# Attention context in two banks, GpSimd's query work placed between VectorE's remainders, VectorE taking the queries' lower halves

## The chip, the cores and the metric

The kernel runs on the 8 cores of one Trainium2 chip, all with the same program and each on its own share: one half of the 1024 tokens of one of 4 batches. The metric is the device time of the slowest core in microseconds.

## The reference

Three steps with residuals, on x of 4 x 1024 x 256:

```python
x = x + 0.5 * ffn(layernorm(x))          # 704 hidden: silu(g) * u, ternary weights with scales
x = x + attention(layernorm(x))
x = x + 0.5 * ffn(layernorm(x))

# attention, 16 heads; a latent of 64 for keys and values
q = einsum(x, q_w)                        # per head 128 plain + 64 rotated
kv_lat, k_pe = split(einsum(x, kv_down_w))
kv = einsum(kv_ln, kv_up_w)               # k_nope (128) and v (128) per head
scores = einsum(query, key) * scale
ctx = einsum(softmax(scores), v)
out = einsum(ctx, out_w)
```

## The kernel before, in words

Everything is computed to nearly float32 precision by splitting each operand of a product into a high and a low half and adding three matrix products. The value part of attention uses a probability in float16 and its remainder in float16. The up-projections of keys and values are folded into the query and output weights, so that scores are a product of a 128-row query (64 of the latent, 64 rotated) with 128-row keys common to all heads.

Each core has 512 queries of 16 heads. They are cut into `NG` = 16 groups n: 256 queries of a pair of heads each, and each group into `HG` = 4 blocks b of 128 queries against 1024 keys. Block number i = 4n + b. Every engine has its own program, written out by hand in order, with semaphores between engines; nothing is scheduled automatically. `reach(engine, semaphore, value)` is a wait where the value is positive. In the loop over n and b:

- TensorE: `scores(n, b)` into one of two pairs of banks (`pre_bank`, `s_pair`); the query projection `project(n+3)` after the second scores; the transposed probabilities times values, `context(n-2, 0)`, after the third scores and its second half `context(n-3, 1)` after the first scores of a group; `output(n-3)` after the fourth.
- VectorE: `maximum` of the next block (L1259), the scaling of the sum (L1265) and its `reciprocal` (L1268), the `remainder` of the block before (L1274), and once per group `context_low` (L1280), the lower half of the context.
- ScalarE: `exps` (L1028) with the sum of each row, `round_off` (L1036) into float16, and per group `latent_queries` (L996, from the bank into `q_sb`), `queries_out` (L1003, the high half) and `context_high` (L1042).
- GpSimd: per group `turn_queries` (L929 three times, L933), which rotates 64 rows of the raw query `q_sb`, and `low_queries` (L793), the query's lower half `q_lo`.
- SP: four DMA transposes per group (L832), each from one block's rounded probability and remainder into `pT_even` or `pT_odd`. The first of a group waits until both halves of the context two groups earlier are done.

Context has one bank, `O_BANK` = bank 3 (the second half of the tensor `pair_23`, in profile rows `pair`). TensorE's `context(n, 0)` therefore waits until `cT_lo` of group n-1 has been taken out of it. The queries' projection has bank 2, the other half of the same tensor.

In the profile's names a number at the end of a buffer's name is left out, and `xn` is a buffer of two halves: the norm's output early on, later scratch for queries (`turned_q` is half 0).

## Time and profile before

| | before |
|---|---|
| median of 3 runs | 392.9 us (391.02 to 394.44) |
| profiled execution | 391.94 us |
| span of its slowest core (core 3), which the page shows | 390.1 us |
| spans of the eight cores | 377.4 to 390.1 us |
| mean granted TensorE clock of the cores | 0.886 to 0.914 |
| longest entry of the chain that ended last | PE 58%, DVE 24%, DMA 7% |

The page is of one execution, on its slowest core. Shares are of its span. The clock is given as a share of 2.4 GHz. In waits, "A <- B" means that A's engine stood idle until B had finished. The attention loop reaches from about 87 us to 349 us; ahead of it are the first feed-forward layer and the preparation of weights, keys and values, behind it the last feed-forward layer.

### The profile page before, as it was taken

Reading aid. Unit: us, or ns where it says so; the run is one execution under the profiler, and the core shown is the slowest. Engines: PE = TensorE matmul, PEld = TensorE weight load, DVE = VectorE, ACT = ScalarE, POOL = GpSimd, SP = SyncE. Lnnn points to the kernel's source line nnn. Section 1 sums busy time; section 2 is a strip of 40 time slices with the busy share of each in tenths; the row PEclk is TensorE's granted clock in tenths of the full one; section 3 lists DMA queues with packets and bytes.
Section 4 is the critical chain, followed back from the end, with each engine's and each line's share of the span. In section 5 each row is a group of like instructions: output and inputs, shape, how many; then the busy total and the mean of one; then the engine's idle time right before and its main releaser. Section 6 shows DMA issues by size and latency. Waiting matters only on the chain.

```text
span 390.1 us, 5798 instructions; the slowest of 8 cores (377.4 to 390.1 us)
## 1 busy us (share of the span) xinstructions
PE 312.9 (80%) x2140; PEld 257.5 (66%) x2140; DVE 256.0 (66%) x461; ACT 215.6 (55%) x332; POOL 170.7 (44%) x152
## 2 busy tenths in 40 slices
PE   7999999968677596967769679696975949579877
PEld 7878888846455475856558557575763738468776
DVE  4579887755999855739497494765839485661332
ACT  2566334248787836648296484845648374561223
POOL 2666737565686637271634725528263000001203
PEclk9999999978999877869699896887969688799989
DMA  6997000000796919485577965939476494956001
GB/s 184 317 308 251 0 16 0 3 1 0 128 186 118 200 23 175 93 160 108 108 143 123 169 122 94 179 63 191 74 141 128 89 163 61 207 96 125 1 2 54
DMA packets 137532, 44.88 MB, mean 115 GB/s; under 512 B 133600, under 2 KB 136416, under 8 KB 136864
## 3 DMA queue, kind: packets, MB, share of 16 engines
q1 hardware_dynamic: 137216, 44.38, 56.9%
q8 instruction: 17, 0.28, 0.3%
q10 hardware_dynamic: 288, 0.14, 0.1%
q14 instruction: 11, 0.09, 0.1%
HBM read 10.43 MB, written 0.52 MB: 28 GB/s over the span
## 4 chain that ended last, share of the span: by engine, by line
PE 58%; DVE 24%; DMA 7%; ACT 4%; issue 3%; POOL 3%; SPq 0%; DVEq 0%; POOLq 0%; ACTq 0%
PE pair L1414 14%; PE s_pair L1397 12%; DVE split L1274 11%; DVE low_max L1259 7%; PE pre_bank L1397 7%; PE pair L542 4%; PE bank L1431 3%; PE pre_bank L542 3%; PE pair L1373 3%; DMA pT_odd<-split 3%; DMA pT_even<-split 2%; PE bank L557 2%; PE pre_bank L633 2%; ACT split L1036 2%; DMA gu_raw<-in_gu 2%
## 5 line engine op out<-in xcount | busy, mean ns | idle before, releaser
L1274 DVE SCALAR_TENSOR_TENSOR split<-prob,rec,split 128x1024 f16<-128x1024 f32 x64 | 89.3, 1396 | 1.0 <-ACT split L1036 0.8
L1259 DVE TENSOR_REDUCE low_max<-s_pair 128x1 f32<-128x1024 f32 x32 | 39.1, 1222 | 73.1 <-PE s_pair L1397 72.8
L1028 ACT ACTIVATE prob<-s_pair,low_max 128x1024 f32<-128x1024 f32 x32 | 35.6, 1113 | 80.6 <-DVE low_max L1259 80.6
L1036 ACT ACTIVATE split<-prob,rec 128x1024 f16<-128x1024 f32 x64 | 73.0, 1142 | 7.1 <-DMA pT_odd<-split 3.6
L793 POOL TENSOR_TENSOR q_lo<-q_sb,q_hi 128x512 fp32r<-128x512 f32 x15 | 29.9, 1994 | 81.8 <-ACT q_hi L1003 81.8
L1414 PE MATMUL pair<-pT_odd,v_lo 128*64 128x256 f16 x128 | 22.1, 330 | 27.5 <-DVE cT_lo L1280 27.5
L1259 DVE TENSOR_REDUCE low_max<-pre_bank 128x1 f32<-128x1024 f32 x32 | 39.0, 1217 | 6.0 <-PE pre_bank L1397 5.2
L1028 ACT ACTIVATE prob<-pre_bank,low_max 128x1024 f32<-128x1024 f32 x32 | 35.7, 1115 | 8.2 <-DVE low_max L1259 8.0
L1414 PE MATMUL pair<-pT_even,v_lo 128*64 128x256 f16 x128 | 21.5, 322 | 23.1 <-DVE cT_lo L1280 23.1
L664 POOL TENSOR_TENSOR h_lo<-hid,h_hi 128x256 fp32r<-128x256 f32 x10 | 7.3, 733 | 70.0 <-ACT h_hi L657 70.0
L929 POOL TENSOR_TENSOR rotated<-q_sb,qcs 32x512 f32<-32x512 f32 x26 | 36.4, 1400 | 2.0
L1397 PE MATMUL s_pair<-kst_hi,q_lo 128*128 128x512 f32 x64 | 29.3, 546 | 4.2 <-ACT prob L1028 4.2
L1414 PEld LDWEIGHTS pair<-pT_odd,v_lo 128*64 128x64 f16 x128 | 9.3, 130 | 32.7 <-issue 32.4
L929 POOL TENSOR_TENSOR xn<-q_sb,qcs 64x512 f32<-64x512 f32 x13 | 22.8, 1750 | 16.2 <-ACT q_sb L996 16.2
L1414 PE MATMUL pair<-pT_odd,v_hi 128*64 128x256 f16 x256 | 29.2, 328 | 0.0
L1414 PE MATMUL pair<-pT_even,v_hi 128*64 128x256 f16 x256 | 28.2, 321 | 0.0
L1414 PEld LDWEIGHTS pair<-pT_even,v_lo 128*64 128x64 f16 x128 | 9.0, 126 | 28.6 <-issue 28.4
L1397 PE MATMUL pre_bank<-kst_hi,q_lo 128*128 128x512 f32 x64 | 21.5, 418 | 5.4 <-ACT prob L1028 5.4
L1397 PE MATMUL s_pair<-kst_lo,q_hi 128*128 128x512 f32 x64 | 25.0, 479 | 0.0
L1397 PE MATMUL s_pair<-kst_hi,q_hi 128*128 128x512 f32 x64 | 24.1, 463 | 0.0
L1397 PEld LDWEIGHTS s_pair<-kst_hi,q_lo 128*128 128x128 f32 x64 | 12.0, 234 | 13.8 <-issue 7.6
L605 POOL TENSOR_TENSOR h_lo<-hid,h_hi 128x512 fp32r<-128x512 f32 x10 | 15.4, 1538 | 12.2 <-ACT h_hi L580 12.1
(221 smaller groups left out, 854.8 us busy)
## 6 DMA issues: line engine op xcount, KB each, us to landing
qn_raw<-in_qn SPq DMA_DIRECT2D x2, 1024.0 KB, 15.0
ow_raw<-in_ow SPq DMA_DIRECT2D x1, 2048.0 KB, 20.3
kvu<-in_kvu SPq DMA_DIRECT2D x1, 1024.0 KB, 11.2
qp_raw<-in_qp SPq DMA_DIRECT2D x1, 1024.0 KB, 20.1
dn_raw<-in_dn SPq DMA_DIRECT2D x1, 768.0 KB, 14.6
x<-in_x SPq DMA_DIRECT2D x2, 256.0 KB, 3.4
gu_raw<-in_gu SPq DMA_DIRECT2D x2, 256.0 KB, 6.5
gu_raw<-in_gu SPq DMA_DIRECT2D x1, 512.0 KB, 7.5
```

Source lines behind the costliest of these rows:

```text
L542: ins = pe.matmul(dst[:, tok], a[:, k, col:col + P], b[:, k, tok], start=(n == 0), stop=(n == len(terms) - 1))
L605: nc.gpsimd.tensor_tensor(low_rows(h_hi, h_lo, j), hid[0:r, j % 2, :], f32(h_hi[0:r, j, :]), ALU.subtract).then_inc(f.hlo, 1)
L793: vec.tensor_tensor(q_lo[n % Q_BUFS][:, :, :], q_sb[:, :, :], f32(q_hi[n % Q_BUFS][:, :, :]), ALU.subtract).then_inc(at.qlo, 1)
L929: nc.gpsimd.tensor_tensor(out[to, :, :], q_sb[here, :, :], qcs[here, n // PAIRS, table, :].unsqueeze(1).to_broadcast([rows_, 2, HC]), ALU. ...
L1028: nc.scalar.activation(prob[i % PROB_BUFS][:, :], S_PAIR[i % 2], ACT.Exp, bias=low_max[n % 2][:, b:b + 1], accum_out=total[n % 2][:, b:b + ...
L1036: nc.scalar.activation(split[i % SPLIT_BUFS][:, 0, :], prob[i % PROB_BUFS][:, :], ACT.Copy, scale=rec[n % 2][:, b:b + 1]).then_inc(at.phi, 1)
L1259: nc.vector.reduce_max(low_max[n % 2][:, b:b + 1], S_PAIR[i % 2], AX, negate=True).then_inc(at.mx, 1)
L1274: nc.vector.scalar_tensor_tensor(split[i % SPLIT_BUFS][:, 1, :], prob[i % PROB_BUFS][:, :], rec[n % 2][:, b:b + 1], split[i % SPLIT_BUFS][ ...
L1373: ins = pe.matmul(query_bank(n)[:, h * HC:(h + 1) * HC], w[:, k, 2 * a + h, :], m[:, k, tok], start=(i == 0), stop=(i == len(terms) - 1))
L1397: ins = pe.matmul(S_PAIR[i % 2][:, e * 512:(e + 1) * 512], q, k[:, e * 512:(e + 1) * 512], start=(t == 0), stop=(t == 2))
L1414: ins = pe.matmul(O_BANK[LAT * h:LAT * (h + 1), 0:HC], v[:, kt, :], pT[n % TURNED_BUFS][:, 2 * h:2 * h + 2, half * KT + kt, :], start=(kt ...
L1431: ins = pe.matmul(Y_BANK[:, t * HID:(t + 1) * HID], c[:, tok], w[:, a, :], start=(a == 0 and t == 0 and i == 0), stop=(a == PAIRS - 1 and ...
```

## The change

Context alternates between two banks (6 and 3) by the parity of the group, so `context(n, 0)` waits for `cT_lo` of group n-2 instead of n-1; `context_high` and `context_low` stand one block earlier in the group (b = 0 instead of 1). The second feed-forward layer's four banks are therefore chosen anew, and the last norm's bank too. GpSimd's program runs over blocks: `lower_total`, a multiplication of one column by the constant 1/2^14 which takes the place of VectorE's scaling, and one of the four pieces of the query's rotation, which waits for the scaled sum of its own block and for the remainder of the block before. The raw query alternates between `q_sb` and the second half of `xn`. VectorE takes `low_queries` for the groups from 3 on, at b = 3, and ScalarE's `queries_out` stands at b = 2 instead of 0.

The diff, without imports of constants and renumbered waits on them:

```diff
@@ -247,14 +248,14 @@
-        QP_BANK, O_BANK, Y_BANK = bank[2], bank[3], bank[7]
+        QP_BANK, O_BANK, Y_BANK = bank[2], [bank[6], bank[3]], bank[7]
         FOLD_BANK, TURN_BANK, WO_BANK = bank[6:8], bank[0:2], bank[7]
 
-        GU2_BANK = [bank[6], bank[4], bank[5], bank[0]]
+        GU2_BANK = bank[4:6] + bank[0:2]
         D2_BANK = [[bank[2][:, 0:HID], bank[2][:, HID:2 * HID]], [bank[3][:, 0:HID], bank[7][:, 0:HID]]]
 
         def norm_bank(m):
-            return T_BANK[m % 2] if m < LAST else [bank[2], bank[1]][m - LAST]
+            return T_BANK[m % 2] if m < LAST else [bank[2], bank[6]][m - LAST]
 
         def query_bank(n):
             return bank[0] if n < 2 else QP_BANK
@@ -621,8 +623,8 @@
         def second_up(pe, e, j):
             if j == 0:
                 pe.wait_ge(ln.lo, LAST + e + 1)
-            if e == 0 and 1 <= j < 4:
-                pe.wait_ge(at.e, HG * NG - 1 if j < 3 else HG * NG)
+            if e == 0 and j < 4:
+                pe.wait_ge(at.e, HG * NG - 1 if j < 2 else HG * NG)
             reach(pe, f2.sg, MT * e + j - 3)
             reach(pe, f2.hf, MT * e + j - 3)
             sides = ((gate_col(j), 0), (up_col(j), HC)) if j < FULL else ((up_col(j), 0),)
@@ -787,10 +789,14 @@
                                     ALU.subtract).then_inc(kv.v_lo, 1)
 
 
+        def raw_queries(n):
+
+            return xn[:, 1, :, :] if n >= LEAD_Q and n % 2 else q_sb
+
         def low_queries(eng, vec, n):
 
             eng.wait_ge(at.qhi, n + 1)
-            vec.tensor_tensor(q_lo[n % Q_BUFS][:, :, :], q_sb[:, :, :], f32(q_hi[n % Q_BUFS][:, :, :]), ALU.subtract
+            vec.tensor_tensor(q_lo[n % Q_BUFS][:, :, :], raw_queries(n)[:, :, :], f32(q_hi[n % Q_BUFS][:, :, :]), ALU.subtract
                               ).then_inc(at.qlo, 1)
 
 
@@ -911,36 +918,53 @@
                 low_queries(pool, nc.gpsimd, 2)
 
                 turned_q = xn[:, 0, :, :]
-
-                def turn_queries(n):
-
-                    if n == LEAD_Q:
-                        pool.wait_ge(pr.wo_hi, N_FOLD)
-                        pool.wait_ge(pr.wo_lo, N_FOLD)
-                    pool.wait_ge(at.qlat, n + 1)
-                    pool.wait_ge(ld.qcs, 16)
-                    middle = LAT + HALF
-                    for i, (out, to, here, table) in enumerate(((turned_q, slice(LAT, P), slice(LAT, P), 0),
-                                                                (rotated, slice(LAT, middle), slice(middle, P), 1),
-                                                                (rotated, slice(middle, P), slice(LAT, middle), 1))):
-                        rows_ = here.stop - here.start
-                        if i:
-                            pool.wait_ge(at.turn, 3 * (n - LEAD_Q) + i)
-                        nc.gpsimd.tensor_tensor(out[to, :, :], q_sb[here, :, :],
-                                                qcs[here, n // PAIRS, table, :].unsqueeze(1).to_broadcast([rows_, 2, HC]),
-                                                ALU.mult).then_inc(at.turn, 1)
-                    pool.wait_ge(at.turn, 3 * (n - LEAD_Q + 1))
-                    nc.gpsimd.tensor_tensor(q_sb[LAT:P, :, :], turned_q[LAT:P, :, :], rotated[LAT:P, :, :], ALU.add
-                                            ).then_inc(at.qtok, 1)
-                    pool.wait_ge(at.qtok, n + 1)
+                middle = LAT + HALF
+                products_of = ((turned_q, slice(LAT, P), slice(LAT, P), 0), (rotated, slice(LAT, middle), slice(middle, P), 1),
+                               (rotated, slice(middle, P), slice(LAT, middle), 1))
+
+                def turn_queries(n, k):
+
+                    done = TURNS * (n - LEAD_Q) + k
+                    if k == 0:
+                        pool.wait_ge(at.qlat, n + 1)
+                        if n == LEAD_Q:
+                            pool.wait_ge(ld.qcs, 16)
+                            pool.wait_ge(pr.wo_hi, N_FOLD)
+                            pool.wait_ge(pr.wo_lo, N_FOLD)
+                    pool.wait_ge(at.lowered, done + 2)
+                    pool.wait_ge(at.plo, done + 1)
+                    raw = raw_queries(n)
+                    if k < TURNS - 1:
+                        out, to, here, table = products_of[k]
+                        nc.gpsimd.tensor_tensor(out[to, :, :], raw[here, :, :],
+                                                qcs[here, n // PAIRS, table, :].unsqueeze(1
+                                                    ).to_broadcast([here.stop - here.start, 2, HC]), ALU.mult
+                                                ).then_inc(at.turn, 1)
+                    else:
+                        nc.gpsimd.tensor_tensor(raw[LAT:P, :, :], turned_q[LAT:P, :, :], rotated[LAT:P, :, :], ALU.add
+                                                ).then_inc(at.turn, 1)
+                    pool.wait_ge(at.turn, done + 1)
+
+                def lower_total(n, b):
+
+                    i = block(n, b)
+                    pool.wait_ge(at.e, i + 1)
+                    nc.gpsimd.tensor_tensor(lowered[n % 2][:, b:b + 1], total[n % 2][:, b:b + 1], lower[:, :], ALU.mult
+                                            ).then_inc(at.lowered, 1)
 
                 output_weights_low(pool, 3)
+                pool.wait_ge(pr.wo_lo, N_FOLD)
                 for n in range(NG):
-                    if n + LEAD_Q < NG:
-                        turn_queries(n + LEAD_Q)
-                        low_queries(pool, nc.gpsimd, n + LEAD_Q)
-                    if n == SECOND_NORM:
-                        norm_root(pool, LAST)
+                    for b in range(HG):
+                        lower_total(n, b)
+                        if n or b:
+                            g, k = divmod(block(n, b) - 1, TURNS)
+                            if g + LEAD_Q < NG:
+                                turn_queries(g + LEAD_Q, k)
+                        if (n, b) == (SECOND_NORM, 2):
+                            pool.wait_ge(at.lowered, block(n, b) + 1)
+                            norm_root(pool, LAST)
+                            pool.wait_ge(ln.rstd, LAST + 1)
                 for e in range(2):
                     for j in range(MT):
                         second_hidden_low(pool, e, j)
@@ -991,16 +1015,21 @@
                 def latent_queries(n):
 
                     act.wait_ge(at.qp, n + 1)
-                    reach(act, at.qlo, n)
+                    reach(act, at.qlo, n if n < LEAD_Q else n - 1)
+                    if n == LEAD_Q:
+                        act.wait_ge(pr.wo_lo, N_FOLD)
                     rows_ = slice(0, LAT if n < LEAD_Q else P)
-                    nc.scalar.activation(q_sb[rows_, :, :], query_bank(n)[rows_, :].rearrange("p (h q) -> p h q", h=2), ACT.Copy
+                    nc.scalar.activation(raw_queries(n)[rows_, :, :], query_bank(n)[rows_, :].rearrange("p (h q) -> p h q", h=2), ACT.Copy
                                          ).then_inc(at.qlat, 1)
 
                 def queries_out(n):
-                    act.wait_ge(at.qtok, n + 1)
+                    if n < LEAD_Q:
+                        act.wait_ge(at.qtok, n + 1)
+                    else:
+                        act.wait_ge(at.turn, TURNS * (n - LEAD_Q + 1))
                     act.wait_ge(at.qlat, n + 1)
                     reach(act, at.s, HG * (n - Q_BUFS + 1))
-                    nc.scalar.activation(q_hi[n % Q_BUFS][:, :, :], q_sb[:, :, :], ACT.Copy).then_inc(at.qhi, 1)
+                    nc.scalar.activation(q_hi[n % Q_BUFS][:, :, :], raw_queries(n)[:, :, :], ACT.Copy).then_inc(at.qhi, 1)
 
                 for j in range(MT + 1):
                     if j == 3:
@@ -1039,7 +1068,7 @@
-                    nc.scalar.activation(cT_hi[:, :], O_BANK[:, 0:HC], ACT.Copy, scale=1.0 / RAISE
+                    nc.scalar.activation(cT_hi[:, :], O_BANK[n % 2][:, 0:HC], ACT.Copy, scale=1.0 / RAISE
@@ -1071,11 +1100,11 @@
                             round_off(n, b - 1)
                         elif n:
                             round_off(n - 1, HG - 1)
-                        if b == 0 and LEAD_Q <= n + LEAD_Q - 1 < NG and n:
+                        if b == 2 and n and n + LEAD_Q - 1 < NG:
                             queries_out(n + LEAD_Q - 1)
                         if b == 1 and n + LEAD_Q < NG:
                             latent_queries(n + LEAD_Q)
-                        if b == 1 and n > LAG_V:
+                        if b == 0 and n > LAG_V:
                             context_high(n - LAG_V - 1)
                     if n == SECOND_NORM + 1:
                         norm_high(act, LAST)
@@ -1261,9 +1290,6 @@
-                    dve.wait_ge(at.e, i + 1)
-                    nc.vector.tensor_scalar(lowered[n % 2][:, b:b + 1], total[n % 2][:, b:b + 1], 1.0 / RAISE, None, ALU.mult
-                                            ).then_inc(at.lowered, 1)
@@ -1318,8 +1344,10 @@
                             remainder(n, b - 1)
                         elif n:
                             remainder(n - 1, HG - 1)
-                        if b == 1 and n > LAG_V:
+                        if b == 0 and n > LAG_V:
                             context_low(n - LAG_V - 1)
+                        if b == 3 and n and n + LEAD_Q - 1 < NG:
+                            low_queries(dve, nc.vector, n + LEAD_Q - 1)
                         if b == 0 and n == PAIRS + LAG_V + 1:
                             residual(0)
                         if b == 0 and n == SECOND_NORM:
@@ -1327,6 +1355,7 @@
                             nc.vector.memset(step[:, :], 0.0)
                             norm_stats(dve, LAST)
                         if b == 3 and n == SECOND_NORM:
+                            dve.wait_ge(at.turn, TURNS * (NG - LEAD_Q))
                             norm_apply(dve, LAST)
                     if n == SECOND_NORM + 1:
                         norm_low(dve, LAST)
@@ -1406,12 +1435,12 @@
                         for b in range(HG):
                             i = block(n, b)
                             pe.wait_ge(at.turned[i % SPLIT_BUFS], 16 * (i // SPLIT_BUFS + 1))
-                        reach(pe, at.cT_lo, n)
+                        reach(pe, at.cT_lo, n - 1)
                     tiles = range(part * KT // 2, (part + 1) * KT // 2)
                     for kt in tiles:
                         for t, (v, half) in enumerate(((v_lo, 0), (v_hi, 1), (v_hi, 0))):
                             for h in range(2):
-                                ins = pe.matmul(O_BANK[LAT * h:LAT * (h + 1), 0:HC], v[:, kt, :],
+                                ins = pe.matmul(O_BANK[n % 2][LAT * h:LAT * (h + 1), 0:HC], v[:, kt, :],
                                                 pT[n % TURNED_BUFS][:, 2 * h:2 * h + 2, half * KT + kt, :],
                                                 start=(kt == 0 and t == 0), stop=(kt == KT - 1 and t == 2),
                                                 skip_group_check=True)
```

On VectorE, in groups 3 and 4: `low_max` is the maximum, `rec` the reciprocal, `split` the remainder, `cT_lo` the context's lower half. Before, one block and the end of the next:

```order
L1259 TENSOR_REDUCE low_max<-pre_bank 128x1 [waits at_s]
L1265 TENSOR_SCALAR lowered<-total 128x1 [waits at_e]
L1268 RECIPROCAL rec<-lowered 128x1 [waits at_lowered]
L1274 SCALAR_TENSOR_TENSOR split<-prob,rec,split 128x1024 [waits at_phi]
L1280 SCALAR_TENSOR_TENSOR cT_lo<-pair,cT_hi 128x256 [waits at_cT_hi]
```

After:

```order
L1288 TENSOR_REDUCE low_max<-pre_bank 128x1 [waits at_s]
L1294 RECIPROCAL rec<-lowered 128x1 [waits at_lowered]
L1300 SCALAR_TENSOR_TENSOR split<-prob,rec,split 128x1024 [waits at_phi]
L799 TENSOR_TENSOR q_lo<-q_sb,q_hi 128x512 [waits at_qhi]
L1288 TENSOR_REDUCE low_max<-s_pair 128x1 [waits at_s]
L1294 RECIPROCAL rec<-lowered 128x1 [waits at_lowered]
L1300 SCALAR_TENSOR_TENSOR split<-prob,rec,split 128x1024 [waits at_phi]
L1306 SCALAR_TENSOR_TENSOR cT_lo<-bank,cT_hi 128x256 [waits at_cT_hi]
```

The scaling has left VectorE, its reciprocal now waits for another engine's result, and `q_lo` stands directly behind a remainder. On GpSimd, the work on one group's query; before:

```order
L929 TENSOR_TENSOR xn<-q_sb,qcs 64x512 [waits ld_qcs,at_qlat]
L929 TENSOR_TENSOR rotated<-q_sb,qcs 32x512 [waits at_turn] x2
L933 TENSOR_TENSOR q_sb<-xn,rotated 64x512 [waits at_turn]
L793 TENSOR_TENSOR q_lo<-q_sb,q_hi 128x512 [waits at_qhi,at_qtok]
```

After, where `lowered` is the scaled sum:

```order
L939 TENSOR_TENSOR xn<-q_sb,qcs 64x512 [waits at_plo,at_lowered,at_qlat]
L952 TENSOR_TENSOR lowered<-total,lower 128x1 [waits at_e,at_turn]
L939 TENSOR_TENSOR rotated<-q_sb,qcs 32x512 [waits at_plo,at_lowered]
L952 TENSOR_TENSOR lowered<-total,lower 128x1 [waits at_e,at_turn]
L939 TENSOR_TENSOR rotated<-q_sb,qcs 32x512 [waits at_plo,at_lowered]
L952 TENSOR_TENSOR lowered<-total,lower 128x1 [waits at_e,at_turn]
L944 TENSOR_TENSOR q_sb<-xn,rotated 64x512 [waits at_plo,at_lowered]
```

Each piece of the rotation now waits for a remainder (`at_plo`), and a scaled sum is queued behind each piece.

## Rows read from the trace of the kernel before

**Rows 1.** The page: busy time of each engine, share of the span, instructions.
```profile
PE 312.9 (80%) x2140; PEld 257.5 (66%) x2140; DVE 256.0 (66%) x461; ACT 215.6 (55%) x332; POOL 170.7 (44%) x152
```

**Rows 2.** Waits: us in total, times, longest us.
```profile
PE pair L1414 <- DVE cT_lo L1280: 50.6, 13, 5.2
```

**Rows 3.** Timeline of TensorE in group 4: start us, us, what [idle before].
```profile
152.46 0.43 PE L1414 MATMUL pair<-pT_even,v_lo 128*64 128x256 f16 x2 [3.31 <-DVE cT_lo L1280]
```

**Rows 4.** Windows: length, each engine's busy us, PEclk, DMA share, GB/s.
```profile
98.00:111.00 13.00, 8.06 (x38) 5.77 (x37) 12.87 (x18) 9.93 (x15) 9.15 (x5) 1.00 0.87 155
...
141.00:158.00 17.00, 13.69 (x92) 11.14 (x91) 10.88 (x17) 10.19 (x15) 8.03 (x5) 0.80 0.76 125
...
193.00:207.00 14.00, 10.70 (x91) 8.72 (x90) 10.79 (x17) 10.14 (x15) 5.80 (x4) 1.00 0.78 123
```

**Rows 5.** Windows of TensorE alone, behind the wait of rows 3.
```profile
152.40:158.10 5.70, 5.64 (x31) 0.50 1.03 142
```

**Rows 6.** Timeline of VectorE, one block to the next.
```profile
195.89 1.22 DVE L1259 TENSOR_REDUCE low_max<-pre_bank 128x1 f32<-128x1024 f32 x1
197.03 0.15 DVE L1265 TENSOR_SCALAR lowered<-total 128x1 f32<-128x1 f32 x1
...
197.28 1.27 DVE L1274 SCALAR_TENSOR_TENSOR split<-prob,rec,split 128x1024 f16<-128x1024 f32 x1
198.47 1.22 DVE L1259 TENSOR_REDUCE low_max<-s_pair 128x1 f32<-128x1024 f32 x1
```

**Rows 7.** Timeline of VectorE: remainders of block 0, 52, and 62 with 63.
```profile
96.52 2.37 DVE L1274 SCALAR_TENSOR_TENSOR split<-prob,rec,split 128x1024 f16<-128x1024 f32 x1
...
301.53 1.27 DVE L1274 SCALAR_TENSOR_TENSOR split<-prob,rec,split 128x1024 f16<-128x1024 f32 x1
...
346.71 2.48 DVE L1274 SCALAR_TENSOR_TENSOR split<-prob,rec,split 128x1024 f16<-128x1024 f32 x2 [0.61 <-ACT split L1036]
```

**Rows 8.** Timeline: VectorE and GpSimd at the same time, two places.
```profile
117.27 1.21 DVE L1259 TENSOR_REDUCE low_max<-s_pair 128x1 f32<-128x1024 f32 x1
117.83 1.27 POOL L793 TENSOR_TENSOR q_lo<-q_sb,q_hi 128x512 fp32r<-128x512 f32 x1 [1.56 <-ACT q_hi L1003]
...
181.89 2.39 DVE L1274 SCALAR_TENSOR_TENSOR split<-prob,rec,split 128x1024 f16<-128x1024 f32 x1
...
181.91 1.30 POOL L793 TENSOR_TENSOR q_lo<-q_sb,q_hi 128x512 fp32r<-128x512 f32 x1 [7.73 <-ACT q_hi L1003]
```

**Rows 9.** Timeline of the last norm: VectorE, GpSimd twice, VectorE.
```profile
369.61 0.15 DVE L387 BATCH_NORM_AGGREGATE mv<-bn 128x2 f32<-128x6 f32 x1
...
369.90 0.20 POOL L393 TENSOR_TENSOR ve<-mv,eps 128x2 f32<-128x2 f32 x1 [2.31 <-DVE mv L387]
370.17 0.69 POOL L395 TENSOR_TENSOR rs<-ve,mhalf 128x2 f32<-128x2 f32 x1
...
370.90 0.74 DVE L402 TENSOR_SCALAR xn<-x,mv,rs 128x256 f32<-128x256 f32 x2 [1.14 <-POOL rs L395]
```

**Rows 10.** GpSimd's groups by form, 132 to 348 us: busy us, mean ns.
```profile
L929 POOL TENSOR_TENSOR rotated<-q_sb,qcs 32x512 f32<-32x512 f32 x20 | 26.2, 1308 | 1.6
```

**Rows 11.** Timeline: `q_lo` on VectorE beside GpSimd, and a `cT_lo`.
```profile
59.89 1.29 POOL L605 TENSOR_TENSOR h_lo<-hid,h_hi 128x512 fp32r<-128x512 f32 x1
...
60.51 1.22 DVE L793 TENSOR_TENSOR q_lo<-q_sb,q_hi 128x512 fp32r<-128x512 f32 x1 [0.59 <-ACT q_hi L1003]
...
203.91 0.42 DVE L1280 SCALAR_TENSOR_TENSOR cT_lo<-pair,cT_hi 128x256 fp32r<-128x256 f32 x1
```

**Rows 12.** Timeline of SP's queue: start us, us to landing, four transposes each.
```profile
110.23 12.07 SPq L832 DMA_TRANSPOSE pT_odd<-split  x4
125.85 9.55 SPq L832 DMA_TRANSPOSE pT_even<-split  x4
...
345.34 10.06 SPq L832 DMA_TRANSPOSE pT_odd<-split  x4
```

More of the change, by code:

```diff
@@ L272, in macaron @@
         step = sbuf(top, "step", [P, 1])
+        lower = sbuf(top, "lower", [P, 1])
         exp_ready = sbuf(top, "exp_ready", [P, 1])
@@ L847, in _ @@
                 nc.gpsimd.memset(mhalf[:, :], -0.5).then_inc(pr.consts, 1)
+                nc.gpsimd.memset(lower[:, :], 1.0 / RAISE).then_inc(pr.consts, 1)
                 pool.wait_ge(pr.zero, 1)
@@ L1279, in context_low @@
                     dve.wait_ge(at.cT_hi, n + 1)
-                    nc.vector.scalar_tensor_tensor(cT_lo[:, :], O_BANK[:, 0:HC], 1.0 / RAISE, f32(cT_hi[:, :]),
+                    nc.vector.scalar_tensor_tensor(cT_lo[:, :], O_BANK[n % 2][:, 0:HC], 1.0 / RAISE, f32(cT_hi[:, :]),
                                                    ALU.mult, ALU.subtract).then_inc(at.cT_lo, 1)
```

9 lines of the change are left out of this document (5 added, 4 removed).

## The prediction

> **What bounds the kernel now.** Read the row of busy times first: TensorE is busy for 80% of the span, VectorE for 66%, and nobody is full [rows 1]. So the question is who waits for whom. The waits view puts 50.6 us, 13 times, on TensorE's context (L1414) waiting for VectorE's `cT_lo` (L1280) [rows 2]: once in each group of four blocks from group 3 on, where `context(n-2, 0)` needs the one bank that `context_low(n-3)` has yet to empty. The timeline shows one such wait, 3.31 us [rows 3], and the windows show what follows it: the first 5.7 us after the wait run at a granted clock of 0.50, which is 1.2 GHz of 2.4 [rows 5]. A whole group then takes 17.00 us at a mean clock of 0.80, while the one group whose clock stayed at 1.00 took some 14 us for the same work, with TensorE busy for 10.70, VectorE for 10.79 and ScalarE for 10.14 [rows 4]. So three engines carry 10 to 11 us of work per group and the group lasts 17: the hole is this wait and the slow matmuls behind it. Before group 3 there is no context yet, and the clock is 1.00 [rows 4].
>
> Blocks are numbered i = 4n + b. Between holes VectorE runs block after block in 2.58 us: maximum at 195.89, the next at 198.47 [rows 6]. VectorE's loop can be timed by the remainders: that of block 0 starts at 96.52, that of block 52 at 301.53, and the last two end at 346.71 + 2.48 = 349.2 [rows 7]. The change touches all that lies between 96.5 and 349.2; what is left after it, 390.1 - 349.2 = 40.9 us, is the second feed-forward layer and its norm.
>
> **Part 1: two banks for context.** `context(n-2, 0)` now needs only `context_low(n-4)`, a whole group earlier, so the 3.3 us waits go. Who could be late there next? The transposed probabilities: those read at 152.46 belong to the batch issued at 125.85, which had landed at 135.4 [rows 3, 12]. So the bank was the reason, and nothing takes its place within 17 us. `cT_hi` and `cT_lo` move one block earlier; `output(n-3)` needs them only after the fourth scores. TensorE then has 10.70 us of work per group [rows 4], 2.7 per block. Its waits are short ones, and in the groups before group 3, with short waits too, the clock was 1.00 [rows 4].
>
> **Part 2: the new loop between VectorE and GpSimd.** This is what I expect to set the pace. GpSimd's turn of a query (one of four pieces per group) waits for the remainder of block i-1; `lower_total(i+1)` is queued behind that turn on GpSimd; VectorE's reciprocal of i+1 waits for `lower_total(i+1)`, and the next remainder is queued behind it. Going round once:
> - remainder's end to GpSimd's start: VectorE ends at 369.76, GpSimd starts at 369.90, 0.14 [rows 9];
> - the turn: 1.31 for the 32-row form [rows 10]. The 64-row forms aren't costed apart, since the 128-row subtraction takes 1.27 too [rows 8]. It runs beside the maximum, which doesn't hold it up: at 117.83 GpSimd needs 1.27 beside a maximum of 1.21 [rows 8];
> - GpSimd to itself: 370.10 to 370.17, 0.07; `lower_total`: no one-column multiplication stands in the trace. The two-column addition takes 0.20 and the two-column power 0.69 [rows 9]. I take 0.20, since this is a plain arithmetic operation too, and keep 0.69 for the range; below I take 0.14, the time of VectorE's own scaling [rows 6];
> - GpSimd to VectorE: 370.86 to 370.90, 0.04 [rows 9]; reciprocal to remainder: the trace shows scaling at 197.03 and remainder at 197.28, of which I give the reciprocal 0.08 (estimate); remainder 1.27 [rows 6].
>
> Sum: 0.14 + 1.31 + 0.07 + 0.20 + 0.04 + 0.08 + 1.27 = 3.11 us per block. VectorE alone would need 2.58 less the scaling's 0.18, 2.40 [rows 6], and is not the bound while turns run.
>
> Beside this, ScalarE needs 10.14 / 4 = 2.5 us a block [rows 4] and TensorE 2.7; both fit into 3.11. `latent_queries(n+3)`, for which the turn's first piece waits, stands on ScalarE directly behind the rounding that the same remainder needs, and is shorter than a remainder: no wait of its own. `cT_lo`, 0.42 [rows 11], lies beside the turn: 0.42 and a maximum of 1.2 are shorter than GpSimd's 1.7. SP's queue doesn't change: its batch of four takes up to 12.07 us [rows 12], less than 4 x 3.11 = 12.4.
>
> **The port.** A remainder beside a GpSimd operation took 2.39 us instead of 1.27, and the two started 0.02 apart: 1.30 of GpSimd, then the rest [rows 8]. The change ends this for remainders, at the price of the waiting above. The remainder of block 0 took 2.37 [rows 7]; without GpSimd beside it, it ends at 96.52 + 1.27 = 97.8.
>
> **Part 3: VectorE takes `q_lo`.** Twelve times while turns run (groups 1 to 12), at b = 3, right behind a remainder, when GpSimd's turn wants to start as well. In the trace this subtraction on VectorE took 1.22, but GpSimd held on until 61.18, so it took 0.55 alone [rows 11]. VectorE goes on without a handoff and GpSimd comes 0.14 later, so VectorE should be first: GpSimd is then 0.5 us late, 12 x 0.5 = 6 us. If GpSimd is first, VectorE is late by 1.3 + 0.55 before its maximum of 1.2, some 3.1 us to the reciprocal against 1.75: 12 x 1.3 = 16 us. I take 6 and keep 16 for the range. The Trainium skill ("SBUF — State Buffer", Who interferes with whom) says that the shared ports are an exclusive lock held for a whole instruction, taken by whichever starts first. The trace agrees with its 2.39 us.
>
> **The sum.** Turns run behind the remainders of blocks 0 to 51. Remainder 52 ends at 97.8 + 52 x 3.11 + 6 = 265.5, and I add 1 us for the residual and the norm's statistics in groups 11 and 13 (estimate: some 0.5 each). That is 266.5, against 302.8 now. Then 11 blocks without turns. VectorE alone: 11 x 2.40 = 26.4; with it one `q_lo`, the norm's application and its lower half, and two `cT_lo`, 2.5 in all (estimate by 0.42 and 0.55 [rows 11]); and the last two blocks' own waits, some 1.0. That gives 296.4 for the end of the last remainder, against 349.2: 52.8 less. Behind it 40.9 us as before: the last batch of transposes starts when context of group 13 is done and took 10.06 from 345.34 [rows 12]. It keeps its place relative to the end of the scores. The second layer's first bank now waits for an exponential that is done by then: nothing. The profiled execution took 391.9, 1.0 below the median of 392.9. 391.9 - 52.8 = 339.1; I predict **339**.
>
> [...]
>
> **The rivals.**
> (a) Something else is late in the short group. DMA: in the last three groups, 10 us each by VectorE, the batch of up to 12.07 would set the pace: 3 x 2.1 = 6 us. GpSimd first at the port: 10 us. TensorE: were its mean clock 0.80 as in the groups of 17 us [rows 4], its work is 10.70 / 0.80 = 13.4 us a group against 12.9, and 11.6 against 10 in the last three: 13 x 0.5 + 3 x 1.6 = 11 us. Any of them gives 345 to 355. For it: the batch is close already. Against: batches of 9.6 us are the usual ones, and the clock was 1.00 in the early groups, with waits in every block. That short waits between matmuls could make the clock swing is a rule of the Trainium skill ("TensorE: Matmul & The Clock Gate", A second HAM failure mode: psum-queue depth-cycling); the trace's early groups speak against it, and by the rule the time is the 350 just worked out.
> (b) The handoffs are dearer than this (each wait an instruction of its own on GpSimd, `lower_total` midway to 0.69): 3.5 us a block, 52 x 0.4 = 20 us more, 359.
> (c) It ends slower. One mechanism: GpSimd's part of the loop. At the port's price, a turn of 2.2 (the remainder's 2.39 shows what a lost port costs [rows 8]) and `lower_total` at 0.69, the loop is 0.14 + 2.2 + 0.07 + 0.69 + 0.04 + 0.08 + 1.27 = 4.5 us: 52 x 1.4 = 73 us more, 412. It decides from 3.11 + 52.8 / 52 = 4.1 us a block on. Against: the waits are set so that the turn never meets a remainder.
> (d) The change doesn't do what it says: TensorE waits at the context all the same, for another releaser, and the loop's gain is lost: 385 to 395. The landing at 135.4 speaks against it.
>
> **How the numbers follow.** Forecast (332 to 344): 0.62. (a) 0.17. (b) 0.10. (c) 0.05. (d) 0.03. Below 332 (handoffs of nearly nothing, `lower_total` 0.14, 2.95 a block, 8 us less: 331): 0.03. The range 331 to 356 holds the forecast, (a) and a little of (b): about 8 in 10. About 1% is what a measurement of this kernel can tell from no change. Faster by over 1%: 0.92; within 1%: 0.03; slower: 0.05.
>
> **What would show it.** Right: no wait of TensorE for `cT_lo` at L1443 worth the name, a granted clock near 1.00 from 98 us to the end of the loop, remainders 1.27 us throughout, turns 1.3, maxima 3.1 us apart until block 52 and about 2.4 after it, and VectorE's reciprocal waiting for GpSimd. Wrong: remainders of 2 us and more, `lower_total` at 0.4 and above, a clock of 0.50 inside the loop, or ScalarE's rounding waiting for transposes for over 1 us per group.

## The result, and the profile after

| | before | after |
|---|---|---|
| median | 392.11 us (391.02 to 394.44, 4 runs) | 345.03 us (344.43 to 345.73, 4 runs) |
| ratio | | 0.8793, 95% interval 0.8746 to 0.884 |
| profiled execution | 391.94 us | 344.83 us |
| its slowest core | core 3, 390.1 us | core 3, 343.0 us |
| spans of the eight cores | 377.4 to 390.1 us | 336.0 to 343.0 us |

The change makes the kernel 12% faster; 339 us was forecast, in a range of 331 to 356. Some executions had the cores of one die at a lower clock and took longer; the ranges include them, the ratios do not. Profiles of after below are of core 3 unless another is named.

The page's busy times, which answer to [rows 1]: TensorE is busy for 85% instead of 80%, and the granted clock in tenths reads 9 (0.9 or more) in nearly all slices.

```profile
PE 292.5 (85%) x2140; PEld 239.3 (70%) x2140; DVE 253.0 (74%) x410; ACT 216.5 (63%) x332; POOL 146.7 (43%) x204
...
PEclk9999989999898999999999999999999899969989
```

The waits (us in total, times, longest us). The wait of [rows 2], 50.6 us of TensorE for `cT_lo` at context, is gone. What is left for `cT_lo` (the last of these rows) lies behind the loop. In its place stands VectorE's reciprocal waiting for GpSimd's scaling, 52 times.

```profile
DVE rec L1294 <- POOL lowered L952: 26.0, 52, 1.8
...
PE bank L1460 <- DVE cT_lo L1306: 5.8, 2, 4.9
```

Windows, the last two of [rows 4] (length, busy us of PE, PEld, DVE, ACT, POOL, then clock, DMA share, GB/s). Where 17 us held 13.69 us of TensorE at a clock of 0.80, they now hold 15.57 at 1.00.

```profile
141.00:158.00 17.00, 15.57 (x129) 12.32 (x128) 14.28 (x18) 13.71 (x21) 8.95 (x11) 1.00 0.93 154
193.00:207.00 14.00, 12.80 (x116) 10.36 (x116) 11.96 (x16) 11.71 (x18) 6.42 (x9) 1.00 1.16 181
```

The timeline of VectorE, which answers to [rows 6]: from maximum to maximum it was 2.58 us, and is 3.11 (140.72 to 143.83). VectorE stands idle for 0.63 ahead of its reciprocal, until GpSimd's scaling is done.

```profile
140.72 1.22 DVE L1288 TENSOR_REDUCE low_max<-s_pair 128x1 f32<-128x1024 f32 x1
142.56 0.17 DVE L1294 RECIPROCAL rec<-lowered 128x1 f32<-128x1 f32 x1 [0.63 <-POOL lowered L952]
142.65 1.27 DVE L1300 SCALAR_TENSOR_TENSOR split<-prob,rec,split 128x1024 f16<-128x1024 f32 x1
143.83 1.22 DVE L1288 TENSOR_REDUCE low_max<-pre_bank 128x1 f32<-128x1024 f32 x1
```

GpSimd in the same block: the remainder before ended at 140.79 (139.53 + 1.26), the piece starts 0.18 later, and the scaling follows 0.07 after the piece's end.

```profile
140.97 1.30 POOL L939 TENSOR_TENSOR xn<-q_sb,qcs 64x512 f32<-64x512 f32 x1 [1.55 <-DVE split L1300]
142.34 0.19 POOL L952 TENSOR_TENSOR lowered<-total,lower 128x1 f32<-128x1 f32 x1
```

The page's groups (busy us, mean ns): no remainder meets GpSimd any more (before, 2.39 was the price of one that did [rows 8]), and a scaling takes 0.196.

```profile
L1300 DVE SCALAR_TENSOR_TENSOR split<-prob,rec,split 128x1024 f16<-128x1024 f32 x64 | 81.2, 1268 | 3.3 <-ACT split L1065 3.3
...
L952 POOL TENSOR_TENSOR lowered<-total,lower 128x1 f32<-128x1 f32 x64 | 12.5, 196 | 28.6 <-ACT prob L1057 24.5
```

**Where the time went**, by the remainders as in [rows 7]: block 0's, block 52's and the last on VectorE's timeline.

```profile
101.89 1.28 DVE L1300 SCALAR_TENSOR_TENSOR split<-prob,rec,split 128x1024 f16<-128x1024 f32 x1
...
267.00 1.26 DVE L1300 SCALAR_TENSOR_TENSOR split<-prob,rec,split 128x1024 f16<-128x1024 f32 x1
...
298.02 1.28 DVE L1300 SCALAR_TENSOR_TENSOR split<-prob,rec,split 128x1024 f16<-128x1024 f32 x1 [0.43 <-ACT split L1065]
```

| stretch (end of remainder to end of remainder), us | forecast | measured | off by |
|---|---|---|---|
| start to block 0 | 97.8 | 103.2 | +5.4 |
| block 0 to block 52 | 168.7 | 165.1 | -3.6 |
| block 52 to the last | 29.9 | 31.0 | +1.1 |
| behind the last, to the end of the span | 40.9 | 43.7 | +2.8 |

The loop's middle was a little better than forecast, both its ends worse.

**The late front.** In the profiled run of after, three cores (2, 3, 4) begin the first remainder at 101.6 to 102.0 and the other five at 95.5 to 96.0; their spans are 341.9 to 343.0 and 336.0 to 336.8. Two timelines show where they part. Core 3, VectorE and then GpSimd:

```profile
32.51 0.75 DVE L384 BATCH_NORM_STATS2 bn<-x 128x6 f32<-128x256 f32 x2 [0.91 <-DMA x<-in_x]
...
37.14 3.21 DVE L404 TENSOR_SCALAR xn<-x,mv,rs 128x256 f32<-128x256 f32 x2
40.27 3.40 DVE L1174 TENSOR_TENSOR uvb<-kvu,rows 128x1024 f32<-128x1024 f32 x1
...
37.76 4.83 POOL L877 TENSOR_TENSOR wq_lo<-qp_raw,wq_hi 128x1024 fp32r<-128x1024 f32 x2
```

Core 0, the same four:

```profile
31.79 0.75 DVE L384 BATCH_NORM_STATS2 bn<-x 128x6 f32<-128x256 f32 x2 [0.22 <-DMA x<-in_x]
...
36.40 1.14 DVE L404 TENSOR_SCALAR xn<-x,mv,rs 128x256 f32<-128x256 f32 x2
37.47 1.21 DVE L1174 TENSOR_TENSOR uvb<-kvu,rows 128x1024 f32<-128x1024 f32 x1
...
37.72 5.58 POOL L877 TENSOR_TENSOR wq_lo<-qp_raw,wq_hi 128x1024 fp32r<-128x1024 f32 x2 [0.65 <-ACT wq_hi L1012]
```

On core 3 a piece of x lands 0.7 us later, and VectorE is late with it. On core 0 VectorE finds the port free, and it is GpSimd that is held (5.58 for its two subtractions, which split the query weights, instead of 4.83). On core 3 GpSimd starts during the first of the two normalisations. The second has to wait, then the product too, and VectorE's 2.35 us become 6.6. TensorE then waits: between 42 and 46 us it is busy for 0.97 us on core 3 and for 4.00 on core 0. Behind that its clock is lower. The windows show 11 matmuls in 3.86 busy us at 0.60 on core 3, and 24 in 4.00 at 1.00 on core 0.

```profile
46.00:50.00 4.00, 3.86 (x11) 3.00 (x12) 3.06 (x13) 0.69 (x1) 1.50 (x4) 0.60 0.00 0
```

```profile
46.00:50.00 4.00, 4.00 (x24) 3.38 (x23) 3.34 (x6) 2.67 (x6) 1.28 (x1) 1.00 0.00 0
```

The Trainium skill ("SBUF — State Buffer", Who interferes with whom) says that a VectorE instruction with two inputs in SBUF, or one in its two-port mode, is blocked for the whole of a GpSimd instruction that got there first; these rows agree for both kinds, the product of two inputs (3.40 instead of 1.21) and the normalisation (3.21 instead of 1.14 for two).

**The last groups.** The timeline of SP's queue (start, us to landing) shows three batches with hardly a gap:

```profile
273.10 10.25 SPq L838 DMA_TRANSPOSE pT_odd<-split  x4
283.45 11.13 SPq L838 DMA_TRANSPOSE pT_even<-split  x4
294.69 9.67 SPq L838 DMA_TRANSPOSE pT_odd<-split  x4
```

ScalarE's rounding of the last blocks waits for them (1.22 us in the row below) and VectorE's remainder for the rounding (1.94 us at 296.30). Behind the last remainder stands `cT_lo` of group 14, the last but one, for which TensorE waits 4.93 us, where it was 2.10 before.

```profile
295.12 1.15 ACT L1065 ACTIVATE split<-prob,rec 128x1024 f16<-128x1024 f32 x1 [1.22 <-DMA pT_even<-split]
```

```profile
300.67 0.58 PE L1460 MATMUL bank<-wo_hi,cT_lo 128*128 128x256 f32 x1 [4.93 <-DVE cT_lo L1306]
```

The windows of the loop, the last groups and what is behind them: a clock of 0.99 in the loop, a DMA share of 0.97 in the last groups too, and a clock of 0.88 behind them.

```profile
103.00:268.00 165.00, 141.07 (x1074) 110.66 (x1074) 141.10 (x187) 131.68 (x192) 80.56 (x104) 0.99 0.97 165
268.00:299.00 31.00, 26.28 (x208) 20.61 (x208) 26.98 (x37) 25.19 (x36) 3.21 (x12) 0.94 0.97 167
299.00:343.00 44.00, 34.71 (x294) 32.68 (x294) 11.71 (x30) 11.42 (x29) 9.66 (x14) 0.88 0.22 46
```

The kernel before, at its own end, for the same two readings:

```profile
350.41 0.38 PE L1431 MATMUL bank<-wo_hi,cT_lo 128*128 128x256 f32 x1 [2.10 <-DVE cT_lo L1280]
```

```profile
352.00:390.00 38.00, 30.48 (x283) 28.76 (x282) 10.21 (x26) 9.69 (x24) 8.94 (x13) 0.96 0.19 42
```

Most of the 4.93 us lies ahead of the last remainder's end: from that end to the end of the wait it is 1.37 us, and was 1.21 before. What makes the tail longer is the clock behind the wait. From the end of the last remainder on, the same 294 matmuls keep TensorE busy for 34.7 us at a mean clock of 0.88, and before for 32.1 at 0.96.

### The profile page after: what moved, and what is told of

It is laid out like the page before. It is cut to its first block, busy times and chain, and to the rows that moved or that the text cites. A ratio compares the mean times of both kernels' runs of the same rounds, so it can differ in the third digit from the quotient of the medians.

```text
span 343.0 us, 5882 instructions; the slowest of 8 cores (336.0 to 343.0 us)
## 1 busy us (share of the span) xinstructions
PE 292.5 (85%) x2140; PEld 239.3 (70%) x2140; DVE 253.0 (74%) x410; ACT 216.5 (63%) x332; POOL 146.7 (43%) x204
## 4 chain that ended last, share of the span: by engine, by line
DVE 31%; POOL 29%; PE 17%; DMA 10%; issue 7%; ACT 3%; SPq 3%; POOLq 1%; DVEq 0%; ACTq 0%
DVE split L1300 19%; POOL rotated L939 11%; DMA x<-in_x 7%; POOL xn L939 5%; PE s_pair L635 3%; POOL lowered L952 3%; DVE rec L1294 3%; POOL q_sb L944 2%; DVE low_max L1288 2%; DVE xn L404 2%; PE pair L544 2%; POOL xn L944 2%; DMA pT_odd<-split 2%; DMA pT_even<-split 2%; POOL wo_lo L505 2%
## 5 line engine op out<-in xcount | busy, mean ns | idle before, releaser
L1300 DVE SCALAR_TENSOR_TENSOR split<-prob,rec,split 128x1024 f16<-128x1024 f32 x64 | 81.2, 1268 | 3.3 <-ACT split L1065 3.3
L1426 PE MATMUL pre_bank<-kst_hi,q_lo 128*128 128x512 f32 x64 | 22.5, 434 | 18.0 <-ACT prob L1057 17.9
L1294 DVE RECIPROCAL rec<-lowered 128x1 f32<-128x1 f32 x64 | 10.4, 162 | 26.0 <-POOL lowered L952 26.0
L939 POOL TENSOR_TENSOR rotated<-xn,qcs 32x512 f32<-32x512 f32 x14 | 19.8, 1417 | 21.4 <-DVE split L1300 21.4
L1426 PEld LDWEIGHTS pre_bank<-kst_hi,q_lo 128*128 128x128 f32 x64 | 9.8, 192 | 23.3 <-issue 19.0
L939 POOL TENSOR_TENSOR rotated<-q_sb,qcs 32x512 f32<-32x512 f32 x12 | 17.3, 1441 | 18.3 <-DVE split L1300 18.3
L952 POOL TENSOR_TENSOR lowered<-total,lower 128x1 f32<-128x1 f32 x64 | 12.5, 196 | 28.6 <-ACT prob L1057 24.5
L1443 PE MATMUL bank<-pT_even,v_hi 128*64 128x256 f16 x256 | 22.4, 277 | 0.0
L1443 PE MATMUL pair<-pT_odd,v_hi 128*64 128x256 f16 x256 | 22.3, 276 | 0.0
L1426 PE MATMUL pre_bank<-kst_lo,q_hi 128*128 128x512 f32 x64 | 20.9, 409 | 0.0
L1426 PE MATMUL pre_bank<-kst_hi,q_hi 128*128 128x512 f32 x64 | 20.9, 408 | 0.0
```

Source lines behind the costliest of these rows:

```text
L939: nc.gpsimd.tensor_tensor(out[to, :, :], raw[here, :, :], qcs[here, n // PAIRS, table, :].unsqueeze(1).to_broadcast([here.stop - here.star ...
L952: nc.gpsimd.tensor_tensor(lowered[n % 2][:, b:b + 1], total[n % 2][:, b:b + 1], lower[:, :], ALU.mult).then_inc(at.lowered, 1)
L1294: nc.vector.reciprocal(rec[n % 2][:, b:b + 1], lowered[n % 2][:, b:b + 1]).then_inc(at.rec, 1)
L1300: nc.vector.scalar_tensor_tensor(split[i % SPLIT_BUFS][:, 1, :], prob[i % PROB_BUFS][:, :], rec[n % 2][:, b:b + 1], split[i % SPLIT_BUFS][ ...
L1426: ins = pe.matmul(S_PAIR[i % 2][:, e * 512:(e + 1) * 512], q, k[:, e * 512:(e + 1) * 512], start=(t == 0), stop=(t == 2))
L1443: ins = pe.matmul(O_BANK[n % 2][LAT * h:LAT * (h + 1), 0:HC], v[:, kt, :], pT[n % TURNED_BUFS][:, 2 * h:2 * h + 2, half * KT + kt, :], sta ...
```

## The experiments

Ratios are to the kernel before, run on the same chip at the same time, with 95% intervals.

**1. The two banks alone**, in the kernel before (the context steps one block earlier with them):

```diff
-O_BANK = bank[3]
+O_BANK = [bank[6], bank[3]]        # by n % 2
-reach(pe, at.cT_lo, n)
+reach(pe, at.cT_lo, n - 1)
```

> The kernel before, with only the two context banks, the context steps one block earlier, and the bank choices that this forces in the second layer. GpSimd's and VectorE's shares of the query work stay as before. Theory 1 (the single bank made the hole; the rest of the change earns nothing by itself): TensorE's wait for the context's lower half is gone, the clock stays near 1.00, and blocks follow each other as in the groups before group 3, some 3.1 us with GpSimd in the way at the port: within 3% of the changed kernel's 345 us. Rival (the work between the remainders is a part of the gain): remainders of over 2 us in most blocks, 355 us or more. Second rival (the handoff to GpSimd costs more than the port did): under 335 us.

Measured: 343.82 us (342.83 to 345.1), ratio 0.8807, 0.8744 to 0.887. That is all of the change's gain from its first part. The page has GpSimd's collisions still in it:

```profile
L1274 DVE SCALAR_TENSOR_TENSOR split<-prob,rec,split 128x1024 f16<-128x1024 f32 x64 | 106.8, 1669 | 3.7 <-ACT split L1036 3.7
```

Blocks take from 2.57 us to 3.6, the latter with a remainder of 2.3 beside an operation of GpSimd; there are 26 such remainders. From the start of the first remainder to that of block 52's it takes 165.0 us, and 165.1 in after: a mixture of short and long blocks came to the same as blocks of 3.11.

**2. One bank, all else of the change** (`O_BANK = [bank[3], bank[3]]`, the context steps at b = 1, the wait for `cT_lo` of n - 1).

> The changed kernel with one context bank again and the context steps at b = 1 again; GpSimd's pieces, its scaling and VectorE's lower queries as changed. Theory 1: the hole is back, 3 to 5 us of TensorE idle per group and slow matmuls after it, and the blocks between take 3.1 us instead of 2.6, so a group takes some 18.5 us against 17 before: 400 us or a little more, slower than before. Rival (the placing of GpSimd's work is a gain of its own): 360 to 385 us.

Measured: 398.93 us (395.25 to 410.42, 5 runs), ratio 1.0179, 1.0076 to 1.0282. Without the banks the rest of the change loses 1.8%, as theory 1 has it. The wait is back, longer than in [rows 2]:

```profile
PE pair L1443 <- DVE cT_lo L1306: 63.1, 13, 6.2
```

**3. The scaling back on VectorE**, banks, pieces and query split as in after:

```diff
 def reciprocal(n, b):
+    dve.wait_ge(at.e, i + 1)
+    nc.vector.tensor_scalar(lowered[...], total[...], 1.0 / RAISE, None, ALU.mult)
-                        lower_total(n, b)        # GpSimd
```

> The changed kernel with the scaling of the sums back on VectorE, ahead of the reciprocal; GpSimd's pieces still wait for the remainders. The round trip through GpSimd is then out of VectorE's way. Theory 1 (the round trip paces the loop): blocks of 2.6 us, a group of about 11.3 us instead of 12.65, until DMA transposes or ScalarE limit it: 325 to 332 us. Rival (DMA transposes of 10 to 12 us per batch, or TensorE, are already the bound): 340 us or more, with ScalarE's rounding waiting for transposes for over 2 us per group.

Measured: 328.02 us (327.71 to 328.11), ratio 0.8399, 0.8345 to 0.8453. It beats both kernels: 17 us less than after. VectorE's timeline, maximum to maximum 2.57 us, with remainders of 1.27 and no wait for GpSimd:

```profile
159.11 1.22 DVE L1287 TENSOR_REDUCE low_max<-s_pair 128x1 f32<-128x1024 f32 x1
160.24 0.14 DVE L1293 TENSOR_SCALAR lowered<-total 128x1 f32<-128x1 f32 x1
160.42 0.16 DVE L1296 RECIPROCAL rec<-lowered 128x1 f32<-128x1 f32 x1
160.50 1.27 DVE L1302 SCALAR_TENSOR_TENSOR split<-prob,rec,split 128x1024 f16<-128x1024 f32 x1
161.68 1.22 DVE L1287 TENSOR_REDUCE low_max<-pre_bank 128x1 f32<-128x1024 f32 x1
```

So an instruction of 0.14 us on VectorE was given away for a wait that makes such a block 0.54 us longer. Over the loop it is 0.33 us a block (first remainder to block 52's, 148.2 us instead of 165.1). A block with `cT_lo` gains less, 2.91 instead of 3.09, since in after `cT_lo` lies beside the wait.

**4. The pieces without their wait for the remainder** (`pool.wait_ge(at.plo, done + 1)` left out; the scaling stays on GpSimd).

> The changed kernel without GpSimd's wait for the remainder ahead of each piece of the query's rotation; nothing needs that wait for its data. A piece then starts right behind its block's scaled sum, mostly beside the maximum. Theory 1: the piece's 1.3 us moves off the round trip, some remainders meet it at the port for 0.3 to 0.5 us, blocks of about 2.8 us: 330 us. Rival (the port matters more than the trip): remainders of 2 us or more, blocks of 3.1 us and more, 345 to 355 us.

Measured: 336.95 us (333.31 to 346.72, 5 runs), ratio 0.8597, 0.851 to 0.8684: 8 us less than after, though remainders have a mean of 1516 ns again. That is neither theory: 330 was the one, 345 or more the other. Blocks average 3.03 us and not 2.8, since a remainder that meets a piece pays in full. The timeline of VectorE and then GpSimd: a remainder and a piece start together, the remainder takes 2.31, and behind the piece even the one-column scaling takes 1.05 and ends 0.05 after the remainder.

```profile
164.35 2.31 DVE L1299 SCALAR_TENSOR_TENSOR split<-prob,rec,split 128x1024 f16<-128x1024 f32 x1
...
164.32 1.27 POOL L938 TENSOR_TENSOR rotated<-q_sb,qcs 32x512 f32<-32x512 f32 x1
165.66 1.05 POOL L951 TENSOR_TENSOR lowered<-total,lower 128x1 f32<-128x1 f32 x1
```

**5. Both: scaling on VectorE, no wait** (edits 3 and 4 together).

> The changed kernel with the scaling of the totals back on VectorE and without GpSimd's wait for a remainder ahead of each piece: the fourth corner of a square whose others are 345.0 (scaling on GpSimd, wait), 337.0 (scaling on GpSimd, no wait) and 328.0 us (scaling on VectorE, wait). Theory 1: what the wait costs is the round trip that it makes with the scaling; with the scaling on VectorE nobody waits for a piece, so the wait only keeps the port clear, and without it remainders of 2.3 us come back in the groups with pieces: 336 to 344 us, the wait worth 8 us or more. Theory 2: TensorE and the transposes pace the loop when nobody waits for GpSimd, and hide the collisions: within 3 us of 328.

Measured: 338.17 us (337.55 to 339.12), ratio 0.8705, 0.8656 to 0.8753. The square is complete, in us:

| | pieces wait for the remainder | they don't |
|---|---|---|
| scaling on GpSimd | 345.0 (after) | 337.0 |
| scaling on VectorE | 328.0 | 338.2 |

The wait gains 10 us if nobody waits for GpSimd, and costs 8 if VectorE does. Neither edit has a worth of its own.

The time is as theory 1 has it, but not by its mechanism: no remainder takes 2.3 (all 64 have a mean of 1267 ns). Without the wait a piece starts with the remainder, 0.03 to 0.05 after it, and it is the piece that is held. It then has the port when VectorE's `q_lo` comes, which takes 1.78 instead of 0.69. The block with `q_lo` lasts 4.28 us instead of the 3.18 of experiment 3, which is 12 times 1.1 us; the whole loop is 11.3 us longer (159.5 and 148.2). The timeline of VectorE, then GpSimd, on core 5:

```profile
155.47 1.78 DVE L799 TENSOR_TENSOR q_lo<-q_sb,q_hi 128x512 fp32r<-128x512 f32 x1
...
154.32 2.39 POOL L938 TENSOR_TENSOR rotated<-xn,qcs 32x512 f32<-32x512 f32 x1 [0.20 <-DVE lowered L1292]
```

**6. One more link in the round trip:** a second one-column multiplication of GpSimd ahead of each scaling, into a cell that nobody reads.

> The changed kernel with one more one-column multiplication on GpSimd (into a cell that nothing reads) ahead of each scaling of a total: 0.20 us busy and 0.07 us of handing on, 0.27 us in a block. Theory 1: the chain VectorE remainder, GpSimd piece, GpSimd scaling, VectorE reciprocal, remainder paces the loop of 53 blocks, so each becomes 3.38 us instead of 3.11, 14 us in all, 356 to 361 us. Theory 2: TensorE or the transposes pace the loop and the chain only fills the time they leave: under 4 us, 345 to 349 us.

Measured: 355.48 us (354.14 to 356.02), ratio 0.9153, 0.9096 to 0.921; 10.5 us over after, where theory 1 had 14 and a range from 356 on. The loop did as theory 1 says: from the first remainder to block 52's 178.6 us instead of 165.1, 13.5 more, and the reciprocal waits for 0.89 where it was 0.63. What came back lies in the last groups, 27.8 us instead of 31.0, and in the tail, 42.6 instead of 43.7. With the loop slower the transposes have no backlog (the last batches take 9.1, 7.6 and 8.4 us, with 2.2 and 1.1 us between them), and TensorE's wait for group 14's `cT_lo` is 2.71:

```profile
311.00 0.38 PE L1465 MATMUL bank<-wo_hi,cT_lo 128*128 128x256 f32 x1 [2.71 <-DVE cT_lo L1311]
```

**7. GpSimd's split of the query weights behind VectorE's product** (L877 waits for `uvb`):

```diff
                 pool.wait_ge(pr.qp_hi, 1)
+                pool.wait_ge(pr.uvb, 1)
                 for k in range(KH):          # wq_lo
```

> The changed kernel, in which GpSimd's two subtractions that split the query weights wait for VectorE's product of values and bias (1.21 us where it has the port to itself, 3.40 behind them). Theory 1: the cores whose first remainder starts at 102 us are late because these subtractions take the port first and hold VectorE's normalisation and product for 4.3 us, after which TensorE runs at a lower granted clock. Then all cores start it at 95 to 97 us and end within 2 us of each other, and the slowest takes 338 to 341 us instead of 345. Theory 2: those cores are late because their loads land later; the wait changes nothing, 344 to 346 us, with the cores as far apart as before.

Measured: 338.62 us (338.25 to 338.93), ratio 0.8711, 0.8657 to 0.8766, 6.4 us under after. The first remainder starts at 95.3 to 97.1 on all eight cores, and the spans lie between 334.9 and 337.1. The timeline of core 3: the product takes 1.21 and GpSimd starts behind it.

```profile
37.09 1.21 DVE L1175 TENSOR_TENSOR uvb<-kvu,rows 128x1024 f32<-128x1024 f32 x1
...
38.45 4.75 POOL L878 TENSOR_TENSOR wq_lo<-qp_raw,wq_hi 128x1024 fp32r<-128x1024 f32 x2 [1.75 <-DVE uvb L1175]
```

**8. Edits 3 and 7 together.**

> The changed kernel with both edits: the scaling of the totals back on VectorE (alone it gave 328.0 us, slowest core 326.2, fastest 318.1 of span), and GpSimd's split of the query weights behind VectorE's product. Theory 1: the late fronts go here too, every core at 318 to 321 of span, 320 to 323 us. Theory 2 (lateness comes from the loads): 327 to 329 us.

Measured: 322.55 us (321.73 to 322.82), ratio 0.8297, 0.8254 to 0.834; spans 317.2 to 320.7. Core 3 of it shows that VectorE is still late at times, 36.98 where the late core of after had 37.14, and that it no longer matters: its first remainder starts at 95.58.

```profile
36.98 1.14 DVE L404 TENSOR_SCALAR xn<-x,mv,rs 128x256 f32<-128x256 f32 x2
...
95.58 1.27 DVE L1303 SCALAR_TENSOR_TENSOR split<-prob,rec,split 128x1024 f16<-128x1024 f32 x1
```

This is the fastest of all that ran: 22.5 us under after, of which 17 are edit 3 and 5.5 edit 7.

**9. That kernel with the queries' subtraction back on GpSimd**, ahead of the piece at b = 3.

> The kernel that gave 322.6 us (scaling of the totals on VectorE, split of the query weights behind the product), with the queries' subtraction (12 of 128x1024) back on GpSimd, ahead of the piece at the third score block of a group and waited for there. VectorE loses 12 times 0.68 us, 8 us. Theory 1: with nobody waiting for GpSimd in a block, VectorE's own work paces the loop, and GpSimd, whose pieces leave it idle half the time, is the cheaper place even if one remainder in each of 12 groups is held at the port (2.3 instead of 1.27 us, 12 us in all, partly beside the wait for maxima): 316 to 322 us. Theory 2: two or three of GpSimd's operations in a row hold the port for 1.3 us each, and the remainder and the next piece both come late: 325 to 335 us, and the move to VectorE was worth its 8 us.

Measured: 328.89 us (327.47 to 331.11, 6 runs), ratio 0.8397, 0.8339 to 0.8455: 6 us slower than experiment 8, as theory 2 has it. These runs were on another chip. As ratios to the kernel before the two are closer, 0.8397 and 0.8297 with intervals that overlap by little; but the slowest of the 4 runs of experiment 8 (322.8) is faster than the fastest of these 6 (327.5), and the loop is 5.5 us longer (153.8 and 148.3). The timeline of GpSimd and then VectorE shows what happens in most of these groups: the subtraction leads straight on to a piece (the remainder that this piece was to wait for is over), and the next remainder starts 0.07 behind it and takes 2.29.

```profile
158.31 2.21 POOL L799 TENSOR_TENSOR q_lo<-xn,q_hi 128x512 fp32r<-128x512 f32 x1
160.60 1.28 POOL L940 TENSOR_TENSOR rotated<-q_sb,qcs 32x512 f32<-32x512 f32 x1
...
160.67 2.29 DVE L1306 SCALAR_TENSOR_TENSOR split<-prob,rec,split 128x1024 f16<-128x1024 f32 x1
```

There are ten such remainders and two of 1.8, which cost 11 us together, and the subtraction gave VectorE back 12 x 0.60 = 7 us (it occupied 158.55 to 159.15 in the kernel of experiment 8); the difference of 4 is most of the loop's 5.5.

## Why the prediction came out as it did

- **Part 1 (banks): right.** The wait is gone, nothing took its place inside the loop, and the clock reads 0.99 over the 165 us from 103 to 268. Context hardly waits for transposes: 1.1 us in all, 3 times. Experiments 1 and 2 show that this part is the whole gain: 12% with it alone, 1.8% lost with the rest alone. The second bank and the earlier context steps were not tried apart.
- **Part 2 (the round trip): right.** 3.11 us was forecast for a block and 3.11 measured. Link by link, forecast and measured: remainder to piece 0.14 and 0.18; piece 1.31 and 1.30; to the scaling 0.07 and 0.07; the scaling 0.20 and 0.19. Experiment 6 shows that this chain paces the loop: a longer link shows in full, 0.26 us a block.
- **The port: right for remainders**, all at 1.27. The prediction did not set this against the wait that pays for it; experiments 1 and 3 to 5 do. In after, the port's gain and the wait's cost come to the same loop as in experiment 1 (165.1 and 165.0). One reading of the prediction is too simple. It says that the port goes to whichever starts first and that [rows 8] agree. Their 2.39 us do, but there the remainder's start is recorded 0.02 us ahead of GpSimd's, and the remainder is the one held. In experiment 4 a remainder recorded 0.03 ahead of a piece kept the port (1.26, the piece 2.38). So starts this close do not tell in a trace who gets it.
- **Part 3: the direction was right, the sizes were off.** VectorE is first at the port, as forecast. The subtraction takes 0.69 and not 0.55, but GpSimd's piece beside it lasts only 1.59 instead of 1.30, which is 12 x 0.29 = 3.5 us and not 6:

```profile
146.91 0.69 DVE L799 TENSOR_TENSOR q_lo<-xn,q_hi 128x512 fp32r<-128x512 f32 x1
...
147.15 1.59 POOL L939 TENSOR_TENSOR rotated<-q_sb,qcs 32x512 f32<-32x512 f32 x1 [1.53 <-DVE split L1300]
```

Of the extra 1 us for the residual and the norm's statistics some 0.2 shows, in one block of 3.32: 52 x 3.11 + 3.5 = 165.2, and 165.1 was measured. By experiment 9 the subtraction's move is worth 6 us in the kernel of experiment 8.
- **Mis-sized: start to block 0, +5.4.** I took over core 3's front of before (96.52). In before, a late front (core 5, 99.3, with a product of 3.42 us) did not set the end. The spans of its cores differed by 13 us, and the long ones had the lower mean clock (390.1 us at 0.886, 377.4 at 0.914). With the loop even, the slowest core is one whose front is late, and the profiled runs of after and of experiments 1 to 6 have one to three such cores each (first remainder at 99.8 to 102.5). Experiments 7 and 8 show the cause by taking it away while pieces of x still land late.
- **Mis-sized: last groups +1.1 and tail +2.8.** This is a piece of rival (a). I gave 11 blocks 2.40 us each by VectorE and kept the tail's 40.9. Batches of 10 to 11 us, back to back, held up the rounding of the last blocks, and the lower clock behind TensorE's wait, 0.88, was not in the sum; it is 2.6 of the tail's 2.8 us. Two runs support this. In experiment 6 the wait is 2.71, the tail's clock 0.92 and the tail 42.6. In experiment 2, with the changed kernel's banks for the second layer and no backlog, they are 2.08, 0.96 and 40.8, so those banks are not the cause. No run took load off the DMA alone.
- **The rivals.** (b) needed 3.5 us a block and (c) over 4.1; it is 3.11. (d) needed a wait at context, and there is none. Of (a), neither TensorE's clock nor GpSimd at the port in the loop came about; the clock held at a mean of 0.99 with short waits in most blocks, with TensorE busy for 141 of 165 us. By the Trainium skill ("TensorE: Matmul & The Clock Gate", A second HAM failure mode: psum-queue depth-cycling) such short waits could have made it swing; these rows show nothing of it.

The net miss of +5.7 us is the sum of four terms, one of which (-3.6) hid part of the others.
